# One block instead of two, maxima of w_q in a round of their own, and the first keys and values ahead of tiles 4 to 7

## The chip, the cores and the metric

The kernel runs on the 8 cores of one Trainium2 chip, without communication between them. Two cores share a sequence of the batch of four: each computes the attention output and the feed-forward of every other block of 64 tokens (512 of 1,024), but the keys and values of all 1,024. Every core loads the weights for itself. The metric is the device time of the slowest core, in microseconds, as the median of several runs. All times below are from one chip and from one profiled execution, unless it says median.

## What is computed

```python
h = table[positions(tokens)]                   # rows of a table, position since the last separator; row 1 after a pad token
x = layernorm(h)
latent = x @ w_kv_down                         # 256 -> 128
k, v = split(latent @ w_kv_up)                 # 128 -> 2 x 1024, 16 heads of 64
q = x @ w_q                                    # 256 -> 1024
h = h + softmax(causal(q k^T / 8)) v @ w_out   # per head
x2 = layernorm(h)
r = relu(bitlinear(x2, w_fc) + gate * (x2 @ v.T @ fast_b.T @ u.T))
out = h + bitlinear(r * r, w_proj)             # bitlinear: ternary weights times a scale per row
```

Products are made in float16 pairs: each float32 operand is split into a high half (ScalarE, `... .Copy`, scaled) and a low half (VectorE, the scaled operand minus the high half), and a product takes three matmuls (high x high, low x high, high x low). A weight is first scaled by `winv`, a power of two from the largest absolute value of its matrix; so no weight can be split before its maximum is known on all partitions.

## The kernel before

It is written by hand, with semaphores, as three blocks (`nc.Block()`), in each of which every engine has its own list of instructions and takes them in order.

**First block** (lines 227 to 515), with tiles of 128 tokens, `KT` = 8 of them, in two groups `g` of four. SP loads the tokens, `u_f`, `fast_b`, all of `w_kv_up` and `w_q`; ScalarE's queue loads `start`, `v`, `w_kv_down` and the gate. GpSimd builds constants; VectorE finds each token's position by a scan over 2 x 1,024 elements (lines 305 to 319); GpSimd gathers the eight tiles with indirect DMAs (line 269). VectorE takes the maxima of `w_kv_down`, `w_kv_up` and `w_q` (line 324), each behind a wait for its load. One round then shares them: TensorE transposes the three columns `top`, VectorE reduces them, TensorE spreads them over the partitions, VectorE makes `winv` (lines 377 to 387). Behind the round come, for each group: statistics (line 332), root, `norm_scales`, the normalised tiles `xn` (lines 354, 426), eight transposes (line 504), the halves of `xT` (434, 362), six matmuls of the latent (491), its halves (439, 367). VectorE's and ScalarE's lists interleave the two groups: statistics of group 1 come before the low halves of group 0. When all rows are in, SP loads `wpr_f`, copies `resid` from `emb`, and loads `wo_f` and `wfc_f`; the row sums of `wpr_f` (line 404) stand before the low half of latent 1. GpSimd makes the masks after the last gather.

**Second block** (from line 694): slots `s` = -4 to 17, in each of which TensorE works on scores of head `s`, maxima of head `s+2`, probabilities times values of head `s-1`, and up to three jobs (`jobs_of`): keys of a pair of heads, `("k", p, half)`, half of the tokens each; queries `("q", p, 0)`; values of four heads and two tiles `("v", p, part)`. Jobs go in turns over two banks: `job_high` (ScalarE, lines 802 to 812), `job_low` (VectorE, 914 to 922). Slots -4 and -3 hold k, k, q of pairs 0 and 1, slot -2 the first two value jobs and the maxima of head 0 (`max_step`, line 1087), slot -1 the other two and the maxima of head 1. SP's list copies each head's halves into `k1`, `q1`, `q2`, `k2` (`lay_out(h)`, six DMAs, three slots ahead) and the negated row maxima into row 64 of `q2` (line 725), for which the head's scores wait (`mx_row`). GpSimd sets row 64 of `k2` to ones with a memset of 1 x 4,096 (line 734); VectorE puts `alive_col` into `v_hi` (line 1002). The exponentials are line 832.

**Third block**: output projection, second layernorm, feed-forward. The change doesn't touch it.

Of the kernel before, what the change touches and what calls it, by code (L numbers as in the profile page):

```python
# [28 lines left out]
P = 128  # L29
# [19 lines left out]
def layer_kernel(nc, tokens, start, table, w_kvd, w_kvu, w_q, w_out, fast_b, w_fc, w_proj, u, v, gate, out):  # L49
# [18 lines left out]
    KVD, KVU, WQ, WO = range(4)  # L68

    with ExitStack() as whole:  # L70
# [12 lines left out]
        pow2 = sb(whole, "pow2", [P, 4], F32)  # L83
        winv = sb(whole, "winv", [P, 4], F32)
# [21 lines left out]
        def row_scales(dve, then, rows, width_, done):  # L106

            s = row_scale[:, rows]
            then(dve.tensor_scalar(s, s, 1.0 / width_, EPS, ALU.mult, ALU.max))
            dve.tensor_scalar(half_scale[:, rows], s, 0.5, None, ALU.mult)  # L110
            dve.tensor_scalar(minus_half[:, rows], s, -0.5, None, ALU.mult).then_inc(done, 1)

        w_hi, w_lo = sem("w_hi"), sem("w_lo")
        wo_in, wpr_in, wfc_in = sem("wo_in"), sem("wpr_in"), sem("wfc_in")
# [23 lines left out]
        with ExitStack() as pre:  # L138
            emb = sb(pre, "emb", [P, KT, C], F32)

            tok_i = sb(pre, "tok_i", [2, T], I32)
            marks = sb(pre, "marks", [2, 1], F32)
            place = sb(pre, "place", [2, T], F32)
            found = sb(pre, "found", [2, T], F32)
            last_found = sb(pre, "last_found", [2, T], F32)
            start_b = sb(pre, "start_b", [P, 1], F32)
            start_next = sb(pre, "start_next", [P, 1], F32)
            place_T = sb(pre, "place_T", [P, KT], F32)
            back = sb(pre, "back", [P, KT], F32)
            col = sb(pre, "col", [P, P], F32)  # L150
            part_no = sb(pre, "part_no", [P, 1], F32)
            alive_row = sb(pre, "alive_row", [P, P], F32)
            tri_f = sb(pre, "tri_f", [P, BLK], F32)
            top_row = sb(pre, "top_row", [3, 1], F32)
            top_diag = sb(pre, "top_diag", [3, 3], F32)
            pos_idx = sb(pre, "pos_idx", [P, KT], U32)
            stats = sb(pre, "stats", [P, KT, 6], F32)
            mv = sb(pre, "mv", [P, KT, 2], F32)
            var = sb(pre, "var", [P, KT], F32)
            std = sb(pre, "std", [P, KT], F32)  # L160
            rstd = sb(pre, "rstd", [P, KT], F32)
            tmp = sb(pre, "tmp", [P, KT], F32)
            minus_mean = sb(pre, "minus_mean", [P, KT], F32)
            xn = sb(pre, "xn", [P, NG, 4, C], F32)
            wkvd_f = sb(pre, "wkvd_f", [P, KC, R], F32)
            wkvu_f = sb(pre, "wkvu_f", [P, 2 * NH * HD], F32)
            wkvd = sb(pre, "wkvd", [P, 2, KC, R], F16)
            v_f = sb(pre, "v_f", [RANK, C], F32)
            fb_f = sb(pre, "fb_f", [RANK, RANK], F32)
            fbT = sb(pre, "fbT", [RANK, RANK], F32)  # L170
            gate_b = sb(pre, "gate_b", [P, 1], F32)
            top = sb(pre, "top", [P, 3], F32)
# [3 lines left out]
            w_in = [sem("kvd_in"), sem("kvu_in"), sem("wq_in")]  # L176
            small_in = sem("small_in")
            early_set = sem("early_set")
            consts_set = sem("consts_set")
            dve_step = sem("dve_step")  # L180
# [4 lines left out]
            top_ready = sem("top_ready")  # L185
            top_T = sem("top_T")
# [3 lines left out]
            fbT_ready = sem("fbT_ready")  # L190
            fbT_copied = sem("fbT_copied")
            fbv_ready = sem("fbv_ready")
            fbv_copied = sem("fbv_copied")
# [12 lines left out]

            MATRICES = [(KVD, wkvd_f[:, :, :], wkvd[:, 0], wkvd[:, 1])]
            for part in range(2):
                cols = slice(NH * HD * part, NH * HD * (part + 1))
                MATRICES.append((KVU, wkvu_f[:, cols], wkvu[:, 0, cols], wkvu[:, 1, cols]))  # L210
            for part in range(2):
                cols = slice(NH * HD // 2 * part, NH * HD // 2 * (part + 1))
                MATRICES.append((WQ, wq_f[:, :, cols], wq[:, 0, :, cols], wq[:, 1, :, cols]))
            EARLY, MEMSETS, IDENT, TRI = 5, 5, 6, 9

            TOP_BANK = 5

            def weight_high(act, n):
                m, w, high, rest = MATRICES[n]
                act.activation(high, w, ACT.Copy, scale=winv[:, m:m + 1]).then_inc(w_hi, 1)  # L220
# [6 lines left out]
            with nc.Block() as block:  # L227
                @block.sync
                def _(sp):
                    sp.dma_start(tok_i[:, :], tokens.broadcast_to([2, T])).then_inc(tokens_in, 16)  # L230
                    sp.dma_start(u_f[:, :, :], u.rearrange("(k p) r -> p k r", p=P)).then_inc(small_in, 16)
                    sp.dma_start(fb_f[:, :], fast_b).then_inc(small_in, 16)
                    sp.dma_start(wkvu_f[:, :], w_kvu).then_inc(w_in[KVU], 16)
                    sp.dma_start(wq_f[:, :, :], w_q.rearrange("(k p) n -> p k n", p=P)).then_inc(w_in[WQ], 16)

# [1285 lines left out]
```

## Time and profile before

| | us |
|---|---|
| median of 3 runs | 239.37 (236.73 to 241.08) |
| profiled execution | 237.39 |
| its slowest core's span (core 4) | 235.5 |
| spans of the cores 0 to 7 | 225.2, 228.3, 234.7, 229.0, 235.5, 228.4, 228.1, 226.1 |
| TensorE busy in the span | 175.7 (75%) |
| VectorE, ScalarE, GpSimd busy | 162.4, 130.9, 111.1 |

A busy time is a sum over the whole span. The stages have different limits, so a stage is read from the timeline, which gives the start and length of each instruction and, in brackets, how long its engine had been idle and what ended that.

### The profile page before, as it was taken

Reading aid. Unit: us, or ns where it says so; the run is one execution under the profiler, and the core shown is the slowest. Engines: PE = TensorE matmul, PEld = TensorE weight load, DVE = VectorE, ACT = ScalarE, POOL = GpSimd, SP = SyncE. Lnnn points to the kernel's source line nnn. Section 1 sums busy time; section 2 is a strip of 40 time slices with the busy share of each in tenths; the row PEclk is TensorE's granted clock in tenths of the full one; section 3 lists DMA queues with packets and bytes.
Section 4 is the critical chain, followed back from the end, with each engine's and each line's share of the span. In section 5 each row is a group of like instructions: output and inputs, shape, how many; then the busy total and the mean of one; then the engine's idle time right before and its main releaser. Section 6 shows DMA issues by size and latency. Waiting matters only on the chain. (4 is left out here: it accounts for less than half of the span.)

```text
span 235.5 us, 5377 instructions; the slowest of 8 cores (225.2 to 235.5 us)
## 1 busy us (share of the span) xinstructions
PE 175.7 (75%) x2079; PEld 125.4 (53%) x2079; DVE 162.4 (69%) x379; ACT 130.9 (56%) x238; POOL 111.1 (47%) x144
## 2 busy tenths in 40 slices
PE   0110016639879999999999999997997788968781
PEld 0110013312435767778677687785676677836561
DVE  5231499884898887888887778689886324585555
ACT  2002055524368987878778877785378533245560
POOL 5470300072017676756666556667369930033450
PEclk9999999997999999999999999999799999999999
DMA  3799189222653344332442244332000000000002
GB/s 66 198 211 77 22 237 290 97 45 59 144 125 77 68 95 100 75 73 61 103 96 63 57 93 102 72 72 63 4 3 0 3 0 3 0 0 3 0 3 90
DMA packets 13773, 17.37 MB, mean 74 GB/s; under 512 B 3362, under 2 KB 9778, under 8 KB 13620
## 3 DMA queue, kind: packets, MB, share of 16 engines
q1 hardware_dynamic: 12772, 15.83, 28.4%
q0 software_dynamic: 384, 1.05, 4.7%
q8 instruction: 17, 0.28, 0.5%
q10 hardware_dynamic: 592, 0.15, 0.3%
q14 instruction: 8, 0.07, 0.1%
HBM read 6.51 MB, written 0.52 MB: 30 GB/s over the span
## 5 line engine op out<-in xcount | busy, mean ns | idle before, releaser
L756 POOL TENSOR_TENSOR prob_lo<-prob 128x448 f16<-128x448 f32 (+1 forms) x80 | 77.0, 968 | 53.6 <-ACT prob L832 51.2
L832 ACT ACTIVATE prob<-ps,coef 128x448 f32<-128x448 f32 (+1 forms) x80 | 58.6, 735 | 27.6 <-PE ps L1074 27.2
L1118 PE MATMUL ps<-v_hi,prob 128*128 128x65 f16 x320 | 39.0, 195 | 2.1 <-POOL prob_lo L756 2.1
L1119 PE MATMUL ps<-v_lo,prob 128*128 128x64 f16 x320 | 39.1, 193 | 0.0
L1074 PE MATMUL ps<-q,k 65*128 65x512 f16 (+7 forms) x128 | 35.7, 291 | 0.0
L1071 PE MATMUL ps<-q,k 128*128 128x512 f16 (+7 forms) x128 | 34.5, 288 | 1.2 <-DMA q<-max_row 1.2
L1118 PEld LDWEIGHTS ps<-v_hi,prob 128*128 128x128 bf16 x320 | 30.8, 98 | 6.0 <-POOL prob_lo L756 1.5
L1119 PEld LDWEIGHTS ps<-v_lo,prob 128*128 128x128 bf16 x320 | 29.2, 99 | 7.9 <-issue 0.3
L1121 PE MATMUL ps<-v_hi,prob_lo 128*128 128x65 f16 x256 | 33.1, 194 | 0.0
L1087 PE MATMUL ps<-k,q 128*128 128x512 f16 (+1 forms) x96 | 30.7, 348 | 0.6 <-DVE row_max L1026 0.4
L1023 DVE CUSTOM_DVE_ANT_0 masked_scores<-ps,causal_f 128x512 bf16<-128x512 f32 x32 | 22.0, 688 | 9.2 <-PE ps L1087 9.1
L1073 PE MATMUL ps<-tri,ident_h 128*128 128x64 bf16 x128 | 24.6, 192 | 0.0
L1121 PEld LDWEIGHTS ps<-v_hi,prob_lo 128*128 128x128 f16 x256 | 24.0, 98 | 0.0
L1293 POOL TENSOR_TENSOR r_sq<-relu 128x256 f32<-128x256 f32 x16 | 9.9, 620 | 28.7 <-ACT relu L1332 27.7
L1026 DVE TENSOR_REDUCE row_max<-ps 128x1 f32<-128x512 f32 x32 | 21.8, 682 | 0.3 <-PE ps L1087 0.3
L1148 PE MATMUL ps<-latT,wkvu 128*128 128x512 f16 x48 | 16.0, 407 | 2.1 <-PEq L227 1.9
L1074 PEld LDWEIGHTS ps<-q,k 65*128 65x128 f16 x128 | 12.4, 97 | 5.4 <-issue 0.2
L1143 PE MATMUL ps<-xT,wq 128*128 128x512 f16 x48 | 13.0, 386 | 3.1 <-DVE k_pair L918 3.0
L1410 DVE TENSOR_TENSOR rT<-r_sq,rT 128x256 f16<-128x256 f32 x16 | 9.2, 592 | 8.2 <-ACT rT L1317 8.2
L1155 PE MATMUL ps<-wkvu,latT 128*128 128x256 f16 x84 | 13.7, 272 | 0.6 <-DVE v_lo L922 0.3
L1071 PEld LDWEIGHTS ps<-q,k 128*128 128x128 f16 x128 | 12.4, 98 | 1.8 <-issue 1.5
L1073 PEld LDWEIGHTS ps<-tri,ident_h 128*128 128x128 bf16 x128 | 12.5, 98 | 1.2
(219 smaller groups left out, 403.1 us busy)
## 6 DMA issues: line engine op xcount, KB each, us to landing
k<-k_pair SPq DMA_DIRECT2D x48, 128.0 KB, 2.4
q<-q_pair SPq DMA_DIRECT2D x48, 64.0 KB, 2.0
wkvu_f<-L_attn_w_kv_up SPq DMA_DIRECT2D x1, 1024.0 KB, 14.0
wq_f<-L_attn_w_q SPq DMA_DIRECT2D x1, 1024.0 KB, 23.6
wpr_f<-L_ffn_w_proj SPq DMA_DIRECT2D x1, 1024.0 KB, 8.1
wo_f<-L_attn_w_out SPq DMA_DIRECT2D x1, 1024.0 KB, 10.7
wfc_f<-L_ffn_w_fc SPq DMA_DIRECT2D x1, 1024.0 KB, 12.8
resid<-emb SPq DMA_DIRECT2D x2, 256.0 KB, 9.1
```

The source lines that it names most:

```text
L756: pool.tensor_tensor(prob_lo[:, h % 2, span], prob[:, h % 2, span], prob[:, h % 2, :].bitcast(BF16)[:, 2 * span.start + 1:2 * span.stop:2] ...
L832: act.activation(prob[:, h % 2, g_at[g]:g_at[g] + g_width[g]], ps[:, S_BANK + n % 2, 0:g_width[g]], ACT.Exp, bias=coef[:, 3:4], scale=coef ...
L1023: dve.tensor_tensor_reduce(masked_scores[:, :], bank, causal_f[:, :], 1.0, MASKED, ALU.add, ALU.max, best).then_inc(mx_red, 1)
L1026: dve.tensor_reduce(best, bank, AX_X, ALU.max).then_inc(mx_red, 1)
L1071: pe.matmul(dst, k1[:, r, keys], q1[:, r, qs], start=True, stop=False)
L1073: pe.matmul(dst[:, 0:BLK], ident_h[:, :], tri[:, :], start=False, stop=False)
L1074: ins = pe.matmul(dst, k2[0:HD + 1, r, keys], q2[0:HD + 1, r, qs], start=False, stop=True)
L1087: ins = pe.matmul(bank[:, o:o + w], q1[:, r, P * t:P * (t + 1)], k1[:, r, key:key + w], start=(m == 0), stop=(not shared))
L1118: pe.matmul(dst, p_hi, v_hi[:, par, kt, a, :], start=(kt == 0), stop=False)
L1119: pe.matmul(dst[:, 0:HD], p_hi, v_lo[:, par, kt, a, :], start=False, stop=False)
L1121: pe.matmul(dst, prob_lo[:, e, o:end], v_hi[:, par, kt, a, :], start=False, stop=False)
L1148: ins = pe.matmul(bank, wkvu[:, wl, P * p:P * (p + 1)], latT[:, xl, BANK * half:BANK * (half + 1)], start=(m == 0), stop=(m == 2))
```

## The change

- The first two blocks become one. The big buffers of the first (`emb`, `xn`, `wkvu_f`) now lie in memory that later stages use (`yT`, `wfc_f`), so the loads of `wpr_f`, `wfc_f` and `wo_f` move from the first block to slots -1, 1 and 3 of SP's list, and the row sums and signs of their matrices to later slots.
- SP's queue starts with the tokens, `w_kv_down`, the two halves of `w_kv_up` (`WK`, `WV`, one DMA each) and `w_q`. `u_f`, `fast_b`, `v` and the gate come after the last gathered row.
- Positions are found by two scans over 8 x 128 elements, with the carry between tiles made by one small matmul and two scans of 8.
- A round is now a product of the identity with the columns of maxima (128 x 384 for three matrices), one matmul with ones, one reduction, and four small operations (`diagonals`, `weight_scales`). There are two rounds: `w_kv_down`, `WK`, `WV`, and later `w_q`.
- The order on VectorE, and so on the others: round 1, splits of the three, group 0 up to its latent, jobs of slots -5 and -4 (keys of pairs 0 and 1 and values, all of tiles 0 to 3), maximum of `w_q`, round 2, split of the first half of `w_q`, group 1 up to its latent, then slots -3 and on.
- Row 64 of `k2` is set by a DMA from a tile of 16 x 256 ones. `fbv` becomes a job of slot -1. GpSimd makes the masks ahead of the gathers.

```diff
             def jobs_of(s):
                 if s < -1:
-
-                    pairs_jobs = [[(kind, p, half) for kind, half in (("k", 0), ("k", 1), ("q", 0))] for p in range(2)]
-                    return (pairs_jobs + [[("v", 0, 0), ("v", 0, 1)]])[s - SLOTS[0]]
+                    return {-5: [("k", 0, 0), ("k", 1, 0), ("v", 0, 0)],
+                            -4: [("v", 0, 1)],
+                            -3: [("k", 0, 1), ("q", 0, 0), ("k", 1, 1)],
+                            -2: [("q", 1, 0), ("v", 0, 2)]}[s]
+                if s == -1:
+                    return [("v", 0, 3), ("fbv", 0, 0)]
...
                 def _(sp):
+                    sp.dma_start(tok_i[:, :], tokens.rearrange("o (t p) -> (o t) p", p=P)).then_inc(tokens_in, 16)
+                    sp.dma_start(wkvd_f[:, :, :], w_kvd.rearrange("(k p) n -> p k n", p=P)).then_inc(w_in[KVD], 16)
+                    sp.dma_start(wkvu_f[:, 0:NH * HD], w_kvu[:, 0:NH * HD]).then_inc(w_in[WK], 16)
+                    sp.dma_start(wkvu_f[:, NH * HD:], w_kvu[:, NH * HD:]).then_inc(w_in[WV], 16)
+                    sp.dma_start(wq_f[:, :, :], w_q.rearrange("(k p) n -> p k n", p=P)).then_inc(w_in[WQ], 16)
...
                     for s in SLOTS:
+                        if s == -1:
+                            sp.dma_start(wpr_f[:, :, :], w_proj.rearrange("(k p) n -> p k n", p=P)).then_inc(wpr_in, 16)
+                        if s == 1:
+                            sp.wait_ge(w_lo, 3)
+                            sp.dma_start(wfc_f[:, :, :], w_fc.rearrange("(k p) n -> p k n", p=P)).then_inc(wfc_in, 16)
+                        if s == 3:
+                            sp.dma_start(wo_f[:, :, :], w_out.rearrange("(k p) n -> p k n", p=P)).then_inc(wo_in, 16)
                         if is_head(s + 3):
                             lay_out(s + 3)
...
                 def _(dve):
+                    def diagonals(m, count):
+                        dve.tensor_tensor(top_diag[:, 0:count, :], ident[:, :].unsqueeze(1).broadcast_to([P, count, P]),
+                                          top[:, m:m + count].unsqueeze(2).broadcast_to([P, count, P]),
+                                          ALU.mult).then_inc(diag_ready, 1)
...
+                    weight_top(KVD, wkvd_f[:, :, :])
+                    weight_top(WK, wkvu_f[:, 0:NH * HD])
+                    next_(weight_top(WV, wkvu_f[:, NH * HD:]))
+                    diagonals(KVD, 3)
+                    dve.wait_ge(top_shared, 1)
+                    weight_scales(KVD, 3, FIRST_BANK)
+                    for n in range(3):
+                        weight_low(dve, n)
+                    statistics(0)
+                    norm_scales(0)
+                    x_low(0)
+                    lat_low(0)
...
-                        if s == SLOTS[0]:
-                            row_scales(dve, then, PR_ROWS, HID, scaled_rows)
+                        if s == -4:
+                            next_(weight_top(WQ, wq_f[:, :, :]))
+                            diagonals(WQ, 1)
+                            dve.wait_ge(top_shared, 2)
+                            weight_scales(WQ, 1, Q_SHARE_BANK)
+                            weight_low(dve, 3)
+                            statistics(1)
+                            norm_scales(1)
+                            x_low(1)
+                            lat_low(1)
...
                 def _(pe):
                     for s in SLOTS:
                         jobs, scores = jobs_of(s), scores_of(s)
+                        if s == -3:
+                            pe.wait_ge(diag_ready, 2)
+                            pe.matmul(ps[:, Q_SHARE_BANK, 0:P], ones[:, :], top_diag[:, 0, :], start=True,
+                                      stop=True).then_inc(top_shared, 1)
+                            transposed_x(1)
+                            latent(1)
```

## Rows read from the trace of the kernel before

**Rows 1.** Cores: span and mean granted TensorE clock of each.

```profile
core 4: 235.5 us, clock 0.983
...
core 7: 226.1 us, clock 0.971
```

**Rows 2.** Timeline of core 4: start us, us, instruction [idle before <-releaser].

```profile
16.23 2.29 DVE L324 TENSOR_REDUCE top<-wkvu_f 128x1 f32<-128x2048 f32 x1 [2.43 <-DMA wkvu_f<-L_attn_w_kv_up]
...
26.32 2.29 DVE L324 TENSOR_REDUCE top<-wq_f 128x1 f32<-128x2048 f32 x1 [7.81 <-DMA wq_f<-L_attn_w_q]
...
29.97 1.39 DVE L332 BATCH_NORM_STATS2 stats<-emb 128x6 f32<-128x256 f32 x4
...
32.28 0.17 DVE L387 TENSOR_SCALAR winv<-winv 128x3 f32<-128x3 f32 x1
...
58.94 0.21 PEld L1087 LDWEIGHTS ps<-k,q 128*128 128x128 f16 x2
...
68.60 0.78 ACT L832 ACTIVATE prob<-ps,coef 128x512 f32<-128x512 f32 x1 [0.80 <-PE ps L1074]
```

**Rows 3.** Timeline of core 7, the same columns.

```profile
9.56 2.29 DVE L324 TENSOR_REDUCE top<-wkvu_f 128x1 f32<-128x2048 f32 x1 [1.26 <-DMA wkvu_f<-L_attn_w_kv_up]
...
19.64 0.43 DVE L332 BATCH_NORM_STATS2 stats<-emb 128x6 f32<-128x256 f32 x1 [1.09 <-DMA emb<-L_tok_weights,pos_idx]
...
22.20 0.16 DVE L349 SCALAR_TENSOR_TENSOR minus_mean<-mv,rstd 128x4 f32<-128x4 f32 x1
...
28.40 2.72 PE L491 MATMUL ps<-xT,wkvd 128*128 128x512 f16 x6 [2.66 <-DVE xT L362]
...
29.37 1.09 ACT L426 ACTIVATE xn<-emb,minus_mean,rstd 128x256 f32<-128x256 f32 x2 [2.06 <-DVE minus_mean L349]
...
31.79 0.69 DVE L367 SCALAR_TENSOR_TENSOR latT<-ps,latT 128x512 f16<-128x512 f32 x1 [0.35 <-ACT latT L439]
...
34.05 1.46 PE L491 MATMUL ps<-xT,wkvd 128*128 128x512 f16 x6 [1.46 <-ACT xT L434]
...
36.39 0.68 DVE L367 SCALAR_TENSOR_TENSOR latT<-ps,latT 128x512 f16<-128x512 f32 x1
...
48.17 0.21 PEld L1087 LDWEIGHTS ps<-k,q 128*128 128x128 f16 x2
...
57.92 0.78 ACT L832 ACTIVATE prob<-ps,coef 128x512 f32<-128x512 f32 x1 [0.86 <-PE ps L1074]
```

**Rows 4.** Core 4: length, busy PE, PEld, DVE, ACT, POOL; PEclk, DMA share, GB/s.

```profile
75.00:100.00 25.00, 25.00 (x355) 18.49 (x355) 20.92 (x47) 20.98 (x38) 17.43 (x21) 1.00 0.42 90
```

**Rows 5.** Groups by form, core 4, to 70 us: busy us, mean ns.

```profile
L1148 PE MATMUL ps<-latT,wkvu 128*128 128x512 f16 x15 | 5.3, 470 | 2.1 <-PEq L227 1.9 <-DVE q_pair L914 0.2
...
L734 POOL MEMSET k<- 1x4096 f16 x1 | 3.5, 3506 | 0.1
...
L1002 DVE CAST v_hi<-alive_col 128x4 f16<-128x4 f32 x2 | 2.9, 2866 | 0.0
...
L922 DVE SCALAR_TENSOR_TENSOR v_lo<-ps,v_hi 128x512 f16<-128x512 f32 x4 | 2.7, 682 | 0.0
...
L225 DVE SCALAR_TENSOR_TENSOR wkvu<-wkvu_f,winv,wkvu 128x1024 f16<-128x1024 f32 x2 | 2.6, 1276 | 0.0
...
L804 ACT ACTIVATE k_pair<-ps 128x512 f16<-128x512 f32 x4 | 2.4, 594 | 2.9 <-PE ps L1148 2.8
...
L220 ACT ACTIVATE wkvu<-wkvu_f,winv 128x1024 f16<-128x1024 f32 x2 | 2.3, 1132 | 0.0
```

**Rows 6.** DMA, us to landing last (loads: core 7); L725: first, last start.

```profile
q<-q_pair SPq DMA_DIRECT2D x48, 64.0 KB, 2.0
...
wpr_f<-L_ffn_w_proj SPq DMA_DIRECT2D x1, 1024.0 KB, 7.5
...
resid<-emb SPq DMA_DIRECT2D x2, 256.0 KB, 8.4
...
L725 SPq DMA_DIRECT2D q<-max_row x16: 572/640/697, 66.0 to 178.0; - x16
```

More of the change, by code:

```diff
@@ new lines, in _ @@
+                    pool.memset(tri_f[:, :], 0.0).then_inc(masks_set, 1)
+                    for h in range(2):
+                        rows = causal_f[BLK * h:BLK * (h + 1), BANK - 3 * BLK:]
+                        pool.wait_ge(masks_set, 3 + h)
+                        pool.affine_select(out=rows, in_=rows, compare_op=ALU.is_ge, fill=MASKED,
+                                           base=P * h, pattern=[[-1, 3 * BLK]],
+                                           channel_multiplier=1).then_inc(masks_set, 1)
@@ new lines, in _ @@
+                    pool.wait_ge(masks_set, 5)
+                    pool.affine_select(out=tri_f[:, :], in_=tri_f[:, :], compare_op=ALU.is_ge, fill=MASK_ADDED,
+                                       base=BLK, pattern=[[1, BLK]], channel_multiplier=-1).then_inc(masks_set, 1)
+                    pool.wait_ge(idx_ready, 1)
+                    for i in range(KT):
+                        pool.indirect_dma_start(
+                            emb[:, i, :], None, table,
+                            bass.IndirectOffsetOnAxis(ap=pos_idx[:, i:i + 1], axis=0)).then_inc(rows_in[i], 16)
@@ L1052, in _ @@
+                        if s == -2:
+                            coefficients()
                 @block.tensor
                 def _(pe):
+                    pe.wait_ge(consts_set, IDENT)
+                    pe.wait_ge(found_ready, 1)
+                    for n in range(2):
+                        pe.transpose(ps[:, 0, KT * n:KT * (n + 1)], last_found[:, n, :], ident[0:KT, 0:KT])
+                    pe.matmul(ps[:, 0, 2 * KT:4 * KT], ones[0:KT, :], ends_diag[:, :, :].rearrange("t n m -> t (n m)"),
+                              start=True, stop=True).then_inc(posT_ready, 1)
@@ L1145, in job_part @@
                         if kind == "k":
+                            if p == 0 and part == 0:
+                                pe.wait_ge(w_lo, 2)
+                                pe.wait_ge(lat_lo, half + 1)
                             for m in ((0, 1), (2,))[part]:
@@ L1150, in job_part @@
                         if kind == "v":
+                            if p == 0 and half == 0 and part == 0:
+                                pe.wait_ge(w_lo, 3)
+                                pe.wait_ge(lat_v0_set, 1)
                             first = NH * HD + QUAD * HD * p
```

649 lines of the change are left out of this document (306 added, 343 removed).

## The prediction

> **What bounds the kernel now.** I read the list of cores first: the metric is the slowest core, and core 4 ends 9.4 us after core 7 [rows 1]. Then the timeline of core 4 beside that of core 7. On core 7 w_kv_up is in at 9.56 and the first exponential starts at 57.92; on core 4 w_kv_up is in at 16.23, VectorE then idles 7.81 us for w_q, which is in at 26.32, and the first exponential starts at 68.60 [rows 2, 3]. From there to the end of the span it is 235.5 - 68.6 = 166.9 us on core 4 and 226.1 - 57.9 = 168.2 us on core 7 [rows 1 to 3]: the rest has one length, and TensorE is busy for all 25 us of a window in its middle (VectorE for 20.9) [rows 4]. So the time is the start of the first exponential on the latest core, plus about 167, plus what lies around the span. The profiled execution took 237.39 against a span of 235.5, 1.9 more; it lies 2 us under the median of 239.37, inside the spread of the runs. I sum on core 4.
>
> What sets the first exponential is a chain: the three maxima wait for w_q (26.32), one round scales all weights (ready at 32.45), the two groups of four tiles are then overlapped: on core 7 the low half of the first latent starts at 31.79 and that of the second at 36.39, only 4.6 us later [rows 2, 3]. Then keys and queries of two pairs, maxima of head 0 (58.94 on core 4), row maxima combined and sent to q2, first exponential [rows 2].
>
> **The change, step by step, on core 4.** The diff makes the order on every engine strictly serial: round for w_kv_down and w_kv_up, tiles 0 to 3, four jobs of keys and values, and only then maximum of w_q, its round, tiles 4 to 7.
>
> 1. w_v is in. The same bytes of w_kv_up lie ahead of it as before; `u_f`, with 1,024 short pieces, no longer does, and w_kv_down now does. Bounds: 16.2 (as now) and 9.6 (as on core 7) [rows 2, 3]. I take 14.7, nearer to this core's own row.
> 2. Its maximum is half of the 2.29 us of one over 2,048 columns: 1.15 [rows 2]. The round: before, from the end of the last maximum (28.61) to `winv` (32.45) 3.84 us, of which the four statistics in between take 1.39, so at most 2.4, and nearer to 2.0 with their aggregation taken off; the new one multiplies and reduces 384 columns instead of 3. Bounds 2.0 and 3.8, I take 2.9 [rows 2]. Then the splits: 0.5 for w_kv_down (a quarter of the width), twice 1.13 on ScalarE and the last 1.28 on VectorE [rows 5], 4.05. Sum 14.7 + 1.15 + 2.9 + 4.05 = 22.8.
> 3. Tiles 0 to 3, all landed by then (core 7: the last statistic at 19.64). Three statistics more, 1.05 [rows 2]; from the fourth to the normalisation 22.36 - 19.64 = 2.7; normalisation, transposes and splits until the latent's matmuls, as for the second group of core 7, 34.05 - 29.37 = 4.7; latent and its two halves 28.40 to 32.48 = 4.1 with the matmuls at 2.72 us (the lower of the clock's two levels), 2.8 with them at 1.46 [rows 3]. Little precedes them on TensorE, so 4.1 here. Sum 12.5: 35.3.
> 4. Four jobs (k, k, v, v). Each needs TensorE 0.7 to 1.4 (three matmuls of 0.24 to 0.47), ScalarE 0.59, VectorE 0.68, in turns over two banks [rows 5]: 4 x 1.1 + 1.3, about 5.8: 41.1.
> 5. w_q (landed long ago, so the 7.81 us wait for it is gone): maximum 2.29, round 2.0 (one block of 128 columns), split 1.13 + 1.28: 6.7 [rows 2, 5]. Sum 47.8. Nothing covers this: VectorE, ScalarE and TensorE each have it next in their own order.
> 6. Tiles 4 to 7: 1.05 + 2.7 + 4.7 + 3.4 (the middle of 2.8 and 4.1) = 11.85: 59.6. Before, this lay beside tiles 0 to 3.
> 7. To the first maxima of head 0: key job 0.75 and query job 1.5 on TensorE, 0.6 and 0.7 for the halves, 2.1 for the copy to q1 [rows 6]: 5.7, so 65.2. Here two things are won. On core 7 the same stretch was 37.1 to 48.2, 11.1 us, because it held four more jobs and because two casts of 4 columns took 2.87 us (both at once) while GpSimd filled one row of k2 for 3.5 us; that fill is now a DMA from a small tile [rows 3, 5].
> 8. Maxima to first exponential: 68.60 - 58.94 = 9.7 [rows 2]: 74.9. In slot -1, SP now issues the 1 MB load of `wpr_f` in front of six copies for head 2 and of the row `max_row` for head 0, for which the first scores wait, and behind them wait the exponentials and everything on ScalarE. By issues alone (0.6 us each, 16 after the low half of the query) the row leaves 7.5 us after the first maxima, where it left 7.1 after them before [rows 2, 6]. The load lands 7.5 us after its issue, and the `resid` copies, issued right behind the load before, landed after 8.4 us, where the copies to q1 and q2 take 2.0 [rows 6]. So a copy behind such a load can wait for it: 0 to 3.6 us, I take 2.2: 77.1. The page "DMA: Bandwidth & Descriptors" of the Trainium skill, section "Anatomy of one DMA", prices a DMA at about 2.0 us plus its bytes at 436 GB/s, an estimate of 4.4 us for this load; by it the row would not be late and the time would be 2.2 us less. The trace has 7.5 us for it, and I go by the trace.
> 9. The rest: 166.9, span 244.0, plus 1.9: **246 us**.
>
> Edits at nothing: the shorter search for positions (8 partitions instead of 2) brings the gathers about 1 us forward, hidden because the weights come later than tiles 0 to 3; without that cover it would win that 1 us. The row sums of w_proj move from before the second latent into slots 0 and 1, 1.15 us each, under TensorE, which has 25 of 25 us against VectorE's 20.9 [rows 4]; uncovered 2.3 us. The loads of `wfc_f` and `wo_f` in slots 1 and 3 stand ahead of copies needed a head later; a head takes 7.5 us [rows 6], just as long as the load, so 0, and up to 3.6 us each if they are late.
>
> **Rivals.** (a) *The late cores are no longer late.* Whatever delays w_kv_up by 6.7 us on core 4 may fall away with 1,024 pieces fewer ahead of it and w_kv_down in one queue with it. Then w_v is in by 9.6 everywhere: 246 - 5.1 = 241, and with core 7's rest (168.2) 242: no change. For it: core 7 has it by 9.6 [rows 3]. Against: core 4's own row, 16.2 [rows 2]. (b) *My stages are too dear*: latents and jobs at the higher clock (-1.4, -0.6 and about -0.5) and no wait behind `wpr_f` (-2.2): 241, no change. For it: the second latent took 1.46 us. Against: before it TensorE had just done transposes and a latent, here it has a gap of 18 us (41.1 to 59.6) with little in it. (c) *All three late loads hold up copies*, 3.6 us each in slots -1, 1 and 3: 246 + 1.4 + 7.2 = 254.6; with one of the two later ones 251. (d) *Faster*: the stretch between the two low halves of the latents, which I price at 24.3 us (35.3 to 59.6), is one in which the engines overlap, tiles 4 to 7 running under the keys and values as the four tiles' groups do now (4.6 us). It decides from about 13 us on: 246 - 11.5 = 234.5. For it: all rows have landed by then on all cores, and the parts stand in one block. Against: each engine takes its list in order, and the maximum of w_q is behind the last value job on VectorE.
>
> **How the numbers follow.** What the measurement can tell from no change is about 2%, here 234.6 to 244.2. Forecast 0.48, (a) 0.20, (b) 0.14, (c) 0.12, (d) 0.06. Slower: most of the forecast (0.45), (c), and a small part of (a): 0.60. Same: the rest of (a) and (b) and a little of the forecast: 0.34. Faster: 0.06. The likeliest case's own range is 242 to 250; the range over the cases is 239 to 252, leaving out (d) and the far end of (c).
>
> **What would show it.** In the profile after: w_v's maximum on the latest core at about 14.7 (9.6 if (a)); the low half of the first latent done at 35, of the second at 59 to 60 on that core, with 5 us less where w_v is early; casts far below the 2.87 us of now; first maxima 6 us after the second latent; the first `max_row` copy taking over 2 us, and the first exponential at 77, then 167 us to the end. What would make it wrong: the second latent by 48 on the latest core, or a rest well off 167. The trace of before can't show whether the same two cores come late again.

## The result, and the profile after

The changed kernel takes **257.1 us** in the median of 10 runs (255.0 to 263.3), the kernel before beside it 238.9 (236.0 to 244.2). The ratio is 1.080, interval 1.074 to 1.087: slower, as forecast, but by 18 us and not by 7. The forecast of 246 and its range of 239 to 252 are both too low.

In some executions of most kernels here a pair of cores gets its rows or weights some 10 us late; a median is over all runs, but a ratio, and a time called undisturbed, only over those without this (of the kernel before, 2 of the 23 beside edits 8, 9, 10 and 12: 233.2 and 235.5 us). The changed kernel's undisturbed median is 256.5 us (ten runs). In its profiled execution (261.8 us) cores 4 and 5 are late. I read core 2, whose span of 249.3 is that of a typical core.

The list of cores, after (span, mean granted TensorE clock):

```profile
core 0: 249.4 us, clock 0.926
core 1: 249.2 us, clock 0.930
core 2: 249.3 us, clock 0.929
core 3: 251.3 us, clock 0.937
core 4: 256.6 us, clock 0.944
core 5: 259.4 us, clock 0.935
core 6: 248.7 us, clock 0.943
core 7: 251.1 us, clock 0.927
```

[rows 1] had 0.983 and 0.971 for the clock; now no core is above 0.944. The timeline of core 2 (start, length, engine, line, operation, and in brackets the idle time ahead of it with its releaser):

```profile
10.01 1.22 DVE L715 TENSOR_REDUCE top<-wfc_f 128x1 f32<-128x1024 f32 x1 [1.93 <-DMA wfc_f<-L_attn_w_kv_up]
...
14.84 0.29 DVE L730 TENSOR_SCALAR winv<-winv 128x3 f32<-128x3 f32 x1
...
31.42 0.69 DVE L803 SCALAR_TENSOR_TENSOR latT<-ps,latT 128x512 f16<-128x512 f32 x1 [3.53 <-ACT latT L581]
...
38.57 2.27 DVE L715 TENSOR_REDUCE top<-wq_f 128x1 f32<-128x2048 f32 x1
...
45.53 1.40 DVE L768 BATCH_NORM_STATS2 stats<-yT 128x6 f32<-128x256 f32 x4
...
53.64 2.72 PE L1041 MATMUL ps<-xT,wkvd 128*128 128x512 f16 x6 [1.50 <-DVE xT L798]
...
57.02 0.69 DVE L803 SCALAR_TENSOR_TENSOR latT<-ps,latT 128x512 f16<-128x512 f32 x1 [3.53 <-ACT latT L581]
...
63.34 0.38 PE L1095 MATMUL ps<-k,q 128*128 128x256 f16 x2 [1.07 <-DMA q<-q_pair]
...
66.96 0.59 SPq L451 DMA_DIRECT2D wpr_f<-L_ffn_w_proj  x1
...
68.92 0.27 ACT L646 ACTIVATE max_row<-ps 4x128 f16<-4x128 f32 x1
...
71.90 0.70 SPq L463 DMA_DIRECT2D q<-max_row  x1
...
75.47 0.58 PE L1077 MATMUL ps<-q,k 128*128 128x512 f16 x1 [4.20 <-DMA k<-k_pair]
...
76.57 0.78 ACT L655 ACTIVATE prob<-ps,coef 128x512 f32<-128x512 f32 x1 [4.38 <-PE ps L1080]
```

What to see: w_v's maximum at 10.0 (no core later than 11.3; `wkvu_f` lies in the memory of `wfc_f` and has its name here, as `emb` has that of `yT`); the low halves of the two latents 25.6 us apart, where [rows 3] have them 4.6 apart; between them, in a row, jobs (32.1 to 38.6), the round of w_q (38.6 to 45.5), tiles 4 to 7; `max_row` ready at 69.2, its copy issued at 71.9 behind the load and six copies, and TensorE idle 4.2 us before its first score. Then the same core by windows (length; busy time of PE, PEld, DVE, ACT, POOL; granted clock; DMA share; GB/s):

```profile
44.00:48.00 4.00, 0.00 (x0) 0.00 (x0) 3.33 (x11) 0.50 (x2) 0.00 (x0) 0.50 0.00 0
...
52.00:56.00 4.00, 2.50 (x7) 0.73 (x6) 1.33 (x2) 0.60 (x1) 0.00 (x0) 0.50 0.00 0
...
76.00:80.00 4.00, 4.00 (x15) 1.70 (x13) 0.87 (x2) 1.80 (x3) 1.27 (x2) 0.50 0.26 57
```

TensorE has nothing to do in 44 to 48. Its granted clock is 0.50 (the lower of its two levels, 1.2 GHz) there, in the second latent, and again in the first scores behind the wait. In the kernel before, the 4 us from the first exponential on were at 1.00 on all eight cores.

### The profile page after: what moved, and what is told of

It is laid out like the page before. It is cut to its first block and busy times, and to the rows that moved or that the text cites. A ratio compares the mean times of both kernels' runs of the same rounds, so it can differ in the third digit from the quotient of the medians.

```text
span 259.4 us, 5378 instructions; the slowest of 8 cores (248.7 to 259.4 us)
## 1 busy us (share of the span) xinstructions
PE 181.6 (70%) x2075; PEld 127.0 (49%) x2075; DVE 164.3 (63%) x390; ACT 130.2 (50%) x237; POOL 106.3 (41%) x147
## 5 line engine op out<-in xcount | busy, mean ns | idle before, releaser
L528 POOL TENSOR_TENSOR prob_lo<-prob 128x448 f16<-128x448 f32 (+1 forms) x80 | 76.1, 954 | 109.4 <-ACT prob L655 106.4
L1077 PE MATMUL ps<-q,k 128*128 128x512 f16 (+7 forms) x128 | 35.1, 293 | 6.2 <-DMA q<-max_row 6.2
L1052 PE MATMUL ps<-ident,yT 128*128 128x128 f32 x16 | 3.9, 428 | 26.9 <-ACT yT L568 26.9
L978 DVE TENSOR_REDUCE row_max<-ps 128x2 f32<-128x512 f32 x16 | 11.1, 691 | 10.2 <-PE ps L1100 10.2
L1052 PEld LDWEIGHTS ps<-ident,yT 128*128 128x128 f32 x16 | 3.1, 224 | 28.4 <-ACT yT L568 28.4
## 6 DMA issues: line engine op xcount, KB each, us to landing
resid<-yT SPq DMA_DIRECT2D x2, 256.0 KB, 3.7
```

What stands on the lines that cost most here:

```text
L528: pool.tensor_tensor(prob_lo[:, h % 2, span], prob[:, h % 2, span], prob[:, h % 2, :].bitcast(BF16)[:, 2 * span.start + 1:2 * span.stop:2] ...
L1077: pe.matmul(dst, k1[:, r, keys], q1[:, r, qs], start=True, stop=False)
```

## Experiments

Theory S: the time went into the serial stretch (tiles 4 to 7 and w_q's round behind the jobs), and behind it into the wait for `max_row`, both with the lower clock level on top. Rivals: all three late loads; the round of w_q alone; the side work on the weights; the clock alone. The edits ran on three chips, each beside the kernel before: 1 to 4, 8 to 10 and 12 on one, 5, 6, 7 and 11 on a second, 13 and 14 on a third. Values by core, such as a stretch in the mean of eight cores, come from one profiled execution of each kernel. "The rest" is the time from the first exponential to the end of the span.

**1. The load of `wpr_f` issued behind the rows.**

```diff
-    if s == -1: sp.dma_start(wpr_f, w_proj)      # in front of lay_out(2), max_row
+    sp.dma_start(wpr_f, w_proj)                  # behind u_f, ahead of lay_out(0)
```

> The changed kernel with one line moved: the 1 MB load of wpr_f is issued behind the small loads after the rows have landed (at about 31 us, when the DMA engines are idle until 60) and no longer in slot -1 in front of the copies for head 2 and of max_row of head 0. Theory: copies behind the load wait for it, and TensorE, which waits 4.2 to 6.8 us for the copy of max_row or k2 before the first scores, falls to the lower of its two clock levels in that wait and starts the scores at it. Then the wait shrinks below 1.5 us, first maxima to first exponential goes from 12.5-16 us back to 9.7-10.5, the stretch behind it loses 1 to 3 us of low clock, and the time falls by 5 to 8 us from 257, to 249-252. Rival, the wait is for the six copies' own issues and transfers, the load hidden behind them: the stretch stays at 12.5 or more and the time within 1 us of the changed kernel's.

Measured 254.3 us (251.0 to 258.9). From the first maxima to the first exponential it took 10.4 to 11.8 us, mean 11.1, where the changed kernel has 12.5 to 15.8, mean 14.0; the kernel before has 9.5. So the load costs 3 us in that stretch: without it, the copy of `max_row` is issued 8.25 us after the first maxima and not 9.0, and the first exponential comes 2.8 us after that issue and not 5.0. Of the excess over the kernel before 1.5 stays, nearly all of it because the copy is still issued later (7.0 there). The median fell by 2.8, half of what I expected; undisturbed, the kernel takes 251.0 and 251.5 us (two runs), 5.3 less than the changed kernel's 256.5 and inside the range that I gave. My reason for part of that was wrong: the rest hardly shortened (171.6 in the mean, 172.1 before the edit), since on seven of eight cores TensorE was at the lower level behind the shorter wait (1.8 to 2.8 us) too. What the two runs have besides is a small spread: their slowest core is 1.1 us above the mean of the eight, in the changed kernel 1.9 to 5.4. Windows from the first exponential on, core 7 and then core 2 of this kernel:

```profile
75.20:79.20 4.00, 3.86 (x29) 2.14 (x28) 3.27 (x9) 3.27 (x7) 2.34 (x3) 1.00 0.52 117
```

```profile
77.50:81.50 4.00, 4.00 (x18) 1.75 (x16) 1.39 (x3) 2.13 (x4) 1.80 (x2) 0.62 0.44 96
```

The one core that kept its clock (29 products against 18 in 4 us, behind a wait of 1.8 us) has the shortest rest, 170.8 us; the others have 171.4 to 172.1.

**2. All three loads there.** As 1, and the loads of slots 1 and 3 directly behind it (`wfc_f` after `w_lo >= 3`, then `wo_f`).

> As the kernel before it, and the 1 MB loads of wfc_f and wo_f leave slots 1 and 3 too and are issued right behind that of wpr_f. Theory: those two are hidden in slots 1 and 3 (TensorE shows no wait for a copy there in the profile of the changed kernel), so the time is that of the kernel with wpr_f alone moved, within 1 us. Rival, each of them holds up copies by up to 3.6 us: another 4 to 7 us fall away.

Measured 253.5 us (250.7 to 256.0), ratio to the kernel before 1.049 (1.036 to 1.061). 0.9 us less than with `wpr_f` alone, and no gain in undisturbed runs (253.4 against 251.2, three runs and two): the loads of slots 1 and 3 are hidden, or nearly so. The rival of three loads falls.

**3. Tiles 4 to 7 beside tiles 0 to 3 again.**

```diff
 statistics(0); norm_scales(0)
+statistics(1)
 x_low(0)
+norm_scales(1)
 lat_low(0)
+x_low(1); lat_low(1)          # ScalarE and TensorE in the same order
 ...
 if s == -4:
     ...                       # maximum, round and split of w_q stay
-    statistics(1); norm_scales(1); x_low(1); lat_low(1)
```

> The changed kernel with tiles 4 to 7 (statistics, normalisation, transposes, splits, latent) taken out of slot -4 and laid beside tiles 0 to 3 again on all three engines, in the order of the kernel before; w_q keeps its round of its own behind the four jobs. Theory: the stretch of 25.5 us between the low halves of the two latents falls to 4.6-5, the first latent comes 1.4 us later, the jobs and the round of w_q stay, so the first maxima come at 51-53 instead of 63-65 and the time falls by 10 to 13 us, to 244-247. Rival, the stretch is long because TensorE works at its lower clock level in it and not because the work is in series: the stretch shortens by less than 6 us.

Measured 246.4 us (244.3 to 257.4; 244.3 to 246.4 in undisturbed runs), ratio 1.023 (1.012 to 1.033): 10.7 us less (11.2 between undisturbed runs), the largest single part. Timeline of core 3, the low halves of the two latents:

```profile
30.76 0.69 DVE L803 SCALAR_TENSOR_TENSOR latT<-ps,latT 128x512 f16<-128x512 f32 x1 [1.81 <-ACT latT L581]
...
35.28 0.69 DVE L803 SCALAR_TENSOR_TENSOR latT<-ps,latT 128x512 f16<-128x512 f32 x1 [2.27 <-ACT latT L581]
```

They are 4.5 us apart. The first maxima came at 53.2 to 54.8 on the six undisturbed cores, about 2 us later than I expected. TensorE has a gap in w_q's round here too, and its clock was 0.50 to 0.60 from 44 to 52 on these cores, in the keys and queries behind it.

**4. One round for all four matrices**, tiles 4 to 7 left behind the jobs.

```diff
-weight_top(WV); diagonals(KVD, 3)
+weight_top(WV); weight_top(WQ); diagonals(KVD, 4)   # w_q's column and splits in front
 ...
-if s == -4: weight_top(WQ) ... weight_low(dve, 3)
```

> The changed kernel with the one round of maxima over all four matrices again (w_q's maximum, column and split ahead of tiles 0 to 3, none behind the jobs); tiles 4 to 7 stay behind the jobs. Theory: the round of its own costs 7 us in the serial stretch (maximum 2.3, round 2.0, split 2.4), its work ahead of tiles 0 to 3 costs 2.3 + 0.4 + 2.4 = 5.1 when w_q has landed by then, so the time falls by 1 to 3 us; if w_q lands late on some core it gains nothing. Rival, the round of its own is what makes the changed kernel slow: the time falls by 6 us or more.

Measured 255.4 us (254.9 to 255.8), ratio 1.062 (1.053 to 1.070): 1.7 us less (1.1 between undisturbed runs). The first latent comes at 36.9 to 39.9, 5 to 8 us later than before this edit, and the second 17.4 to 19.0 us behind it. In this order the round of its own mostly moves work; it isn't what makes the kernel slow.

**5. The clock by itself.**

```diff
+for _ in range(8):  pe.matmul(ps[:, 4, :], wkvd[:, 0, 0, :], xT[:, 0, 0, 0:BANK])   # ahead of w_q's round
 pe.matmul(ps[:, Q_SHARE_BANK, 0:P], ones, top_diag)
+for _ in range(18): pe.matmul(...)       # behind it
 transposed_x(1); latent(1)
 ...
+for _ in range(12): pe.matmul(...)       # ahead of the first scores
```

> The changed kernel with 38 matrix products of 128x512 that nobody reads, put into three gaps in which TensorE has nothing to do: 8 ahead of the round of w_q, 18 behind it, 12 between the maxima of head 1 and the first scores of head 0. Their results go to a free bank; everything else is as in the changed kernel. It measures the clock by itself. Theory: with TensorE kept at work its granted clock stays at the upper level; the second latent then takes 1.46 us instead of 2.72, its transposes, keys and queries lose another 1 to 1.5 us, and the scores behind the wait for the copy start at the upper level, 1.5 to 2.5 us less from the first exponential to the end; together 4 to 5 us from 257, to 252-253. Rival, the lower level is there for another reason than TensorE's own gaps: the granted clock stays at 0.5 in the same places and the time does not fall, or rises where the products are in the way.

Measured 255.2 us (252.4 to 257.6; 252.4 and 253.9 undisturbed, some 3 us less). On three cores of eight the transposes of tiles 4 to 7 took 1.09 us and not 1.97, on three 1.49 to 1.73, on two still 1.97; core 5:

```profile
50.15 1.09 PE L1052 MATMUL ps<-ident,yT 128*128 128x128 f32 x8 [2.59 <-ACT yT L568]
```

But behind them TensorE waited for the splits of x, the clock was 0.57 in 52 to 56, and the latent kept its 2.72 us, where I had expected 1.46. Behind the wait for `max_row` five cores were at 1.00 and their rest is 170.2 us in the mean (168.3 to 171.0); the three that fell had 171.8 (171.4 to 172.1). So that fall goes with 1.6 us here. It isn't always as much: in edit 9 three cores kept 1.00 and five fell, and their rests are 171.0 and 171.2; and the kernel before has rests from 166.9 to 170.7 with the clock at 1.00 everywhere. The clock adds to theory S, and is not a cause by itself.

The clock goes with another scatter. The same products behind the second latent of the changed kernel, core 0 and then core 1:

```profile
56.51 0.81 PE L1159 MATMUL ps<-latT,wkvu 128*128 128x512 f16 x3 [1.50 <-DVE latT L803]
57.16 1.46 PE L1151 MATMUL ps<-xT,wq 128*128 128x512 f16 x6
```

```profile
57.98 1.44 PE L1159 MATMUL ps<-latT,wkvu 128*128 128x512 f16 x3 [1.50 <-DVE latT L803]
59.21 2.17 PE L1151 MATMUL ps<-xT,wq 128*128 128x512 f16 x6
```

Core 1's products take as long as at the lower level, and its first maxima start 7.6 us after the low half of the latent, where core 0 needs 6.3.

**6. Edits 2 and 3 together.**

> The two edits that helped, together: tiles 4 to 7 beside tiles 0 to 3 (246.4 us alone, 10.7 less than the changed kernel) and the three 1 MB loads right behind the rows (253.5 alone, 3.6 less). Theory: they lie in different stretches and add, 257.1 - 10.7 - 3.6 = 243, with 10.5 to 11.5 us from the first maxima to the first exponential instead of 12.5 to 15. Rival, the loads of 3 MB in a row now lie under the keys, queries and copies of heads 0 and 1, which come 10 us earlier, and hold these up instead: 246 or more.

Measured 245.3 us (242.4 to 253.5), ratio 1.023 (1.017 to 1.029), where edit 3 alone has the same ratio. The wait did shrink (11.4 us from maxima to exponential, 14.2 with edit 3 alone), but the first maxima came up to 3 us later (53.2 to 57.5): what 3 MB of loads free in one place they take in the other. Whether 1 or 2 us are left can't be told.

**7. The order of the kernel before, in the changed kernel.** One round, both groups of tiles, then pairs, then values, with all three loads early. The jobs are abbreviated here (`k01` is `("k", 0, 1)`, `q0` is `("q", 0, 0)`); the lists of the engines change with them.

```diff
-SLOTS = range(-5, NH + 2)
+SLOTS = range(-4, NH + 2)
-{-5: [k00, k10, v00], -4: [v01], -3: [k01, q0, k11], -2: [q1, v02]}; -1: [v03, fbv]
+{-4: [k00, k01, q0], -3: [k10, k11, q1], -2: [v00, v01]};          -1: [v02, v03, fbv]
```

> The changed kernel with the order of the kernel before put back: one round for all four matrices, tiles 4 to 7 beside tiles 0 to 3, keys and queries of both pairs first and values behind them, and the three loads behind the rows. It keeps the rest of the change: one block, the new order of the loads, the short search for positions, the row of ones by a copy, the signs of the weights two slots later. Theory: what made the changed kernel slow is the order alone; without it w_q is in by 15 us on every core, no core is 8 to 10 us late as cores 2 and 4 were before, the casts no longer wait for a fill (2.9 us), so the first exponential starts at 55-58 on all cores, the rest takes 170, and the time is 229-235, 3 to 4% under the kernel before. Rival, some other part of the change costs the time (the signs later, the one block): the rest stays at 172 or more, and the time at 238 or above.

Measured 240.0, 240.7, 252.2 and 252.7 us, where the kernel before has 239.4. Four cores start the first exponential at 56.9 to 60.1, but the others at 61.8 to 66.2. Four cores wait 3.2 to 5.2 us for the first copies to q1. The wait of TensorE on core 1 (in total, times, longest):

```profile
PE ps L1090 <- DMA q<-q_pair: 5.2, 1, 5.2
```

On core 1 a copy to q1 issued at 46.05 landed at 53.98, and the last of the three loads, issued ahead of it, at 53.21. And ScalarE loads the table of the exponential only when `fbv` is out:

```profile
55.12 0.47 ACT L607 ACTIVATE fbv_f<-ps,gate_b 128x256 f32<-128x256 f32 x1 [1.53 <-PE ps L1169]
...
55.62 1.28 ACT L657 ACT_TABLE_LOAD   x1
...
56.91 0.78 ACT L657 ACTIVATE prob<-ps,coef 128x512 f32<-128x512 f32 x1
```

Hence the next two: `fbv` in slot -2, and fewer bytes ahead of the copies.

**8. As 7, `fbv` in slot -2, only `wpr_f` early.**

> The changed kernel with the order of the kernel before (as a_old_front: one round, tiles 4 to 7 beside 0 to 3, both pairs' keys and queries first), but only wpr_f loaded right behind the rows; wfc_f and wo_f stay in slots 1 and 3, and the small product fbv goes from slot -1 to slot -2. In a_old_front TensorE waited 3.2 to 5.2 us for the first copies to q1 on half of its cores, with 3 MB of loads just ahead of them, and ScalarE loaded the table of the exponential (1.28 us) only after fbv. Theory: with 1 MB ahead of the copies the maxima start at 46-47 on every core, the first exponential at 55.5-57, the rest takes 169-171, and the time is 229-234, below the kernel before by 2 to 4%. Rival, the slowest of eight cores is again 8 us behind for another reason (gathers, w_q): 238 or more.

Measured 233.6 us (231.7 to 243.9, 13 runs; the kernel before beside it 239.1); the ratio is 0.993 (0.985 to 1.0005), so a gain over the kernel before isn't shown. On seven cores the first maxima start at 43.4 to 47.6 and the first exponential at 53.5 to 59.2. The time is 23.5 us under the changed kernel, with its single block, its search, the loads at its start and its row of ones all kept.

**9. As 8, with `wpr_f` back in slot -1**, so nothing but the order (the single round with it), the slot of `fbv` and the memory of `top_diag` differs from the changed kernel.

> The same kernel, but wpr_f too is loaded where the changed kernel loads it, in slot -1 in front of six copies and max_row; so it is the changed kernel with nothing but its order on the engines put back. Theory: the copy of max_row waits for that load again, TensorE waits 4 to 6 us in front of the first scores and falls to its lower clock level, and the time is 4 to 6 us above that of a_old_wpr. Rival, in this order the load is hidden: within 1.5 us of a_old_wpr.

Measured 236.2 us (234.7 to 248.6), ratio 1.007 (0.999 to 1.014): 2.5 us above 8 (3.1 between undisturbed runs, 236.0 and 232.9), less than the 4 to 6 that I expected. Five cores of eight wait 2.4 to 3.7 us ahead of the first scores for copies issued behind the load, three only 0.6 to 0.9; why these are spared isn't shown. Core 5:

```profile
PE ps L1075 <- DMA k<-k_pair: 3.7, 1, 3.7
```

So the order, with `fbv`, is worth 257.1 - 236.2 = 20.9 us (20.5 between undisturbed runs).

**10. As 8, with w_q's round for itself** behind the second latent.

> As a_old_wpr, with one part of the change alone: w_q has its round of maxima for itself, behind the low half of the second latent and ahead of all keys and queries. Theory: its maximum (2.3), round (2.0) and splits (2.4) stand in a row there where nothing else runs, 6.7 to 7 us, less the 2 to 3 us that its maximum and high half took in front before: the first maxima come 4 to 5 us later than in a_old_wpr and the time is 4 to 6 us longer (TensorE at its lower clock level behind the gap included). Rival, w_q's maximum alone is worth what its absence in front saves: within 2 us.

Measured 237.3 us (236.6 to 237.5), ratio 1.012 (1.000 to 1.024): 3.7 us above 8, or 4.4 between undisturbed runs (237.3 and 232.9). The first maxima come at 50.6 to 53.4. With edit 3's 10.7 that leaves some 6 of the 20.9 us for which no edit stands alone; that two value jobs run ahead of the first query is in them and wasn't tried by itself. The timeline of core 2 of this kernel, w_q's maximum behind the latent:

```profile
36.46 0.69 DVE L801 SCALAR_TENSOR_TENSOR latT<-ps,latT 128x512 f16<-128x512 f32 x1 [2.27 <-ACT latT L579]
...
37.06 2.27 DVE L713 TENSOR_REDUCE top<-wq_f 128x1 f32<-128x2048 f32 x1
```

**11. The kernel before, the row of k2 by a copy.**

```diff
-pool.memset(k2[HD:HD + 1, :, :], ONE_ROW)
+pool.memset(row_of_ones[:, :], ONE_ROW)                 # [16, 256]
+sp.dma_start(k2[HD:HD + 1, :, :] as 16 rows, row_of_ones)
```

> The kernel before with one edit, the row of k2 filled by a copy from a small tile of 16 rows and no longer by a fill of 3.5 us on GpSimd's queue. Theory: the two casts of 4 columns on VectorE, which took 2.87 us together beside that fill, fall below 0.5 us, the first maxima and the first exponential come 2 to 3 us earlier and the time falls by as much, to 237-238 where the kernel before has 240. Rival, the casts are slow for another reason, or the copies wait for something else by then: within 1 us of the kernel before.

Measured 237.3 us (234.4 to 243.5; the kernel before 239.4), ratio 0.992 (0.985 to 0.9994). The casts, 2.87 us in [rows 5], on core 0:

```profile
36.97 0.28 DVE L1006 CAST v_hi<-alive_col 128x4 f16<-128x4 f32 x2
```

That the casts were held up by the fill is shown, and on the six cores that had their weights early the first maxima come at 44.1 to 47.3, where they came at 47.3 to 49.4. The gain in time, 2 us, is what I expected, but its interval only just leaves out none.

**12. The kernel before, `u_f` behind w_q.**

```diff
-sp.dma_start(u_f, u)         # 1,024 pieces, second on the queue
 ... fb_f, wkvu_f, wq_f
+sp.dma_start(u_f, u)
```

> The kernel before with one load moved: u_f, 1,024 short pieces, is issued behind w_q and no longer ahead of fast_b, w_kv_up and w_q. Two of the eight cores of the kernel before had w_kv_up 4 to 7 us and w_q 10 to 12 us later than the other six, and set its time. Theory, the pieces ahead of it on the queue make it late on the cores that share their memory side with others: without them all cores start the first exponential at 57-60, and the time falls from 239 to 231-233. Rival, the late cores come from the sum of the loads or from the gathers beside them, not from u_f: two cores are late again and the time stays within 1.5 us of the kernel before.

Measured 231.8 us (230.2 to 245.2; the kernel before 239.1), ratio 0.984 (0.972 to 0.997). The ratio, taken against the two best runs of the kernel before, says less than the 7.3 us between the medians. w_q's maximum starts at 13.2 to 14.7 on all eight cores, where two cores of the kernel before had 23.4 and 26.3. In the profiled execution two cores are late all the same, from their gathers: core 2 moves 35 GB/s with a DMA share of 1.02:

```profile
18.00:23.00 5.00, 0.22 (x2) 0.13 (x1) 0.43 (x1) 0.00 (x0) 0.07 (x1) 1.00 1.02 35
```

The late weights go away with this edit, the late rows don't.

**13. The side work on the weights** in the slots of the kernel before, in the kernel of edit 2.

```diff
-PR_ROWS_AT = (0, 1);   PR_SIGNS_AT = range(2, 6); FC_ROWS_AT = (4, 5); FC_SIGNS_AT = range(6, 14); WO_TOP_AT = (8, 10)
+PR_ROWS_AT = (-2, -1); PR_SIGNS_AT = range(0, 4); FC_ROWS_AT = (1, 2); FC_SIGNS_AT = range(4, 12); WO_TOP_AT = (4, 6)
```

> The changed kernel with all three loads right behind the rows (as a_all_early), and the side work on the weights back in the slots where the kernel before has it: row sums of w_proj ahead of the first scores (slots -2 and -1) and not in slots 0 and 1, signs of w_proj in slots 0 to 3 and not 2 to 5, of w_fc in 4 to 11 and not 6 to 13, row sums of w_fc in 1 and 2, maxima of w_out in 4 and 6. It measures whether the 2 to 3 us by which the stretch from the first exponential to the end grew (169.2 us before as mean of eight cores, 171.7 in a_all_early) come from this side work. Theory one, they do: VectorE's row sums of 1.15 us delay the row maxima of heads 2 and 3, and the stretch falls to 169-170, the time by 2 us from 253.5. Theory two, they come from TensorE's lower clock level behind its wait for the copy of max_row, and a few of the gaps behind it: the stretch stays at 171-172 on cores that fall to the lower level and is 1 us less on those that don't, and the time stays within 1 us of a_all_early.

Measured 252.1 us (250.3 to 252.5), ratio 1.058 (1.045 to 1.071). The rest is 169.3 to 171.9 us, mean 170.3, where the kernel of edit 2 has 171.7. So about 1.4 of its growth of 2.4 goes with the side work, and not with the clock, which was 0.61 to 0.77 in the 4 us from the first exponential on, on all eight cores, though TensorE had waited only 0.4 to 1.4 us. The time fell by 1.4 too, within the scatter of four runs on another chip. Edit 8 agrees: it has the side work in the changed kernel's slots and the clock at 1.00 on all eight cores, and its rest is 170.3, 1.1 over the kernel before.

**14. Edits 11 and 12 together**, in the kernel before.

> The kernel before with the two edits that were tried alone: the row of k2 by a copy from a small tile (239.4 to 237.3 us), and u_f's 1,024 pieces issued behind w_q (231.8 where the kernel before had 239.1). Theory: they lie in different places and add; the first maxima come at 46-48 and the first exponential at 56-58 on all cores, and the time is 228-231, 3 to 4% below the kernel before. Rival, the copy of the row now waits in SP's queue, or the 2.9 us are given back in front of the first scores, where TensorE waits for the copies anyway: the time is that of b_u_last, 231 to 232.

Measured 231.4 us (228.1 to 241.6; the kernel before 240.2), ratio **0.966** (0.957 to 0.975): faster than both kernels. In its three undisturbed runs it takes 228.1 to 230.1, median 229.7, where edit 12 alone has 230.9. The first maxima come at 45.4 to 50.7. The times alone can't tell whether the two add up or the rival holds, which said 231 to 232. On core 2 both maxima start early, and the clock is 1.00 up to the first exponential at 55.0:

```profile
12.85 2.27 DVE L326 TENSOR_REDUCE top<-wkvu_f 128x1 f32<-128x2048 f32 x1
15.04 2.27 DVE L326 TENSOR_REDUCE top<-wq_f 128x1 f32<-128x2048 f32 x1
```

## Why the prediction was wrong, step by step

Core 2 of the changed kernel against the sum (which was made for core 4):

| step | predicted | measured | off |
|---|---|---|---|
| 1 w_v's maximum starts | 14.7 | 10.0 | -4.7 |
| 2, 3 from there to the end of the first latent | 20.6 | 22.1 | +1.5 |
| 4 four jobs | 5.8 | 6.5 | +0.7 |
| 5 w_q: maximum, round, split | 6.7 | 7.0 | +0.3 |
| 6 tiles 4 to 7 | 11.85 | 12.2 | +0.35 |
| 7 to the first maxima | 5.7 | 5.6 | -0.1 |
| 8 to the first exponential | 11.9 | 13.3 | +1.4 |
| 9 the rest | 166.9 | 172.7 | +5.8 |
| span | 244.0 | 249.3 | +5.3 |

The middle of the chain, the serial stretch, was right in place and nearly in size: 24.3 us forecast, 25.6 measured, and edit 3 shows its price, 10.7 us (I had 11.85 in step 6). What failed is above all the term for the rest, step 9, and that nothing in the sum stood for the slowest of eight cores once the late weights were gone. The failed steps one by one:

**Step 1, and what I built on it.** I took the late core of one profile as the core that sets the time. Rival (a) was right there: w_v is in by 10 to 11 on every core, and edit 12 points to u_f's pieces as what had made it late. But (a)'s price was wrong too. It would have given 242, and the typical core alone needs 249.3.

**Step 9, the largest miss.** From two cores I read that the rest has one length. Over the eight cores it goes from 166.9 to 170.7, and the 166.9 that I took is the shortest; their mean was 169.25. That is 2.35 of the 5.8. The rest grew besides by 2.8 us, to 172.1 in the mean, and core 2 lies 0.7 above that. For the growth edits 5 and 13 give two causes, the side work in slots 0 to 5 (1.4; 1.1 by edit 8) and the lower level behind the wait (1.6 in edit 5, only 0.2 in edit 9); how they share it is open. I had costed the row sums "under TensorE" at nothing, from a window at 75 to 100 us in which TensorE is full; they start at 81 to 93 us here, one head apart, in slots 0 and 1. For the lower level behind the wait, 0.50 here, my sum had nothing.

**Step 8.** The mechanism was right, a copy behind the load of `wpr_f`. Its size was not: 14.0 us in the mean of the eight cores where I had 11.9. The wait itself I had nearly right: from the issue of the row's copy to the first exponential it takes 5.0 us in the mean, with the load out of the way 2.8 (edit 1), so 2.2, as I took. But I had let the row leave 7.5 us after the first maxima, and it left 9.0 after them in the mean (8.6 on core 2). The load's own issue and longer issues behind it are 0.8 of that (edit 1 has 8.25); what delays the rest isn't shown. The Trainium skill, "DMA: Bandwidth & Descriptors", section "Two DMAs through the same engine are not ordered", says that within one queue of one DMA engine descriptors start in order. The trace agrees: the first copy behind the load, issued at 67.66, landed at 73.45, the load at 73.58, and the row's copy of 1 KB, issued at 71.90, was awaited until about 75.4. The estimate of 4.4 us that step 8 takes from the section "Anatomy of one DMA" of that page of the Trainium skill is its fit for DMAs issued by GpSimd; SP issues this load, and it took 6.2 to 9.5 us.

**Step 2.** From the end of the maximum to `winv` it took 3.9 us, where I took 2.9 out of 2.0 to 3.8: the matmul over 384 columns takes 1.65 us by itself.

**The slowest of eight.** What is left of 257.1 - 246 = 11.1 is not in the table: 5.3 are. In undisturbed runs the slowest core has a span of 251.9 to 256.4, median 254.2, 4.9 above the 249.3 of core 2, and 2.4 to 3.3 lie around the span, where I had 1.9. In the kernel before I had this spread inside step 1, on core 4. It didn't go away with the late weights: any core can be late by its gathers, by the wait for `max_row` (12.5 to 15.8 us in step 8) or by the clock behind the latent (1.3 us). Which of them sets the time in a run is open.

Of the rivals, (b), cheaper stages, fell: behind the gaps that the serial order opens TensorE ran as slowly as at its lower level, 1.97 us for eight transposes and 2.72 for six products in both latents and in the first two key jobs. (The granted clock in the profile reads 1.00 up to 36 us; it is the lengths that show the slow products there.) (c), three loads, was near in its number (254.6) and wrong in its reason (edit 2: under 1 us for two of them together). (d), overlap, is excluded by 25.6 us. What the profile was to show came out for steps 3 to 7, with the 5 us less that (a) said; the line "a rest well off 167" named the point at which it failed.

## What to carry to other kernels

Before two stages that overlapped are put in a row, count each engine's gap in the new order: here the stages cost their 11 us, and the gaps a few more through the granted clock. A large load needs a place in the queue where no short copy for a waiting engine is issued behind it before it has landed; three such loads together only moved the wait here. Sum on a typical core, take the stretch that you don't change as the mean over all cores, and add the spread of the slowest as a term of its own.

## What the runs showed of the hardware

- The length of the wait just ahead doesn't tell TensorE's clock. In the 4 us from the first exponential on, the granted clock was 0.61 to 0.77 behind waits of 1.8 to 2.8 us (seven of eight cores of edit 1) and of 0.4 to 1.4 us (edit 13), and 1.00 behind waits of 0.8 to 1.3 us (the kernel before) and of 1.8 us (core 7 of edit 1). The Trainium skill, "TensorE: Matmul & The Clock Gate", section "HAM oscillation — how this bites in real kernels", describes a kernel in which a wait for a transfer makes each block start at the lower clock; the trace agrees (0.50 from 76 to 80 us, behind the wait of 4.2 us, on core 2 of the changed kernel).
- Two casts of 4 columns on VectorE took 2.87 us beside a fill on one partition by GpSimd, and 0.28 without it (edit 11, on all eight cores).
- With 64 KB in 1,024 pieces ahead of 2 MB of loads, w_q was some 10 us late on two cores of eight; with the pieces behind them (edit 12) on none.
- In some executions the gathers of a pair of cores ran at 32 to 44 GB/s with a DMA share of 0.75 to 1.11, where other cores have some 70. Edits 4 and 10 had none in their four runs each, too few to say that they removed it.
